# A graph network's edge stage: counting edges by source in 25 dense chunks, or in one split one-hot with three units per tile

## The chip, the core and the metric

The kernel runs on one core of one Trainium2 chip. The time is the device time of one launch in microseconds, the median of three runs. TensorE (PE) does the matmuls, VectorE (DVE), ScalarE (ACT) and GpSimd (POOL) the elementwise work; SyncE (SP) only issues transfers. Matmuls accumulate into PSUM, eight banks of 512 fp32 columns on 128 partitions. TensorE's clock has two levels, 1.2 and 2.4 GHz; a granted clock of 1.00 in the profile is the higher one.

## The reference

The input is a graph with 3125 nodes of 256 features and 50,000 edges with 64 features each, sorted by destination (about 3125 times the square of a uniform number, so low destinations have many more edges). Four graph layers follow one another: three graph convolutions, one attention layer, one layer with edge features, two more attention layers, each group ending in a sum with its input and a layer norm. Cut to what the edge stage serves:

```python
# graph convolution: messages of source rows, summed by destination
msg = h[row] * norm[:, None]
out = jax.ops.segment_sum(msg, col, num_segments=n_nodes)
...
# layer with edge features
e = jax.nn.relu(ea @ ee_w1 + ee_b1) @ ee_w2 + ee_b2
msg = x[src] + e
agg = jax.ops.segment_sum(msg, dst, num_segments=n)
```

Since all layers share the edges, the kernel first turns them into a dense matrix of counts, `A[src, dst]` = number of edges from `src` to `dst`, and sums `relu(ea @ ee_w1 + ee_b1)` by destination (the second weight can follow the sum). Every later layer is then dense.

## The kernel before

Nodes are cut into 25 blocks of 125 (`P` = 125, `NB` = 25), edges into 400 tiles of 125, two tiles to a pair (`NPAIR` = 200). `stage_windows` (L66 to L161) finds for each block of 125 destinations the first and the last pair that has an edge into it; these go through DRAM to a table `windows`, which each engine reads into registers with a register load ahead of each block (`next_window`, L213). Pairs that straddle two blocks are done in both.

`stage_edges` (L164 to L457) is one program per engine; each engine runs its own loop over blocks `b` and, inside, over the pairs `j` of the block's window, and counts finished pairs in a register `done`. The engines meet by semaphores alone. Per pair:

- SP loads the edge features `ea` (L256) into one of two slots.
- VectorE builds for each of the two tiles a one-hot of the destination within the block, `dst_hot` (L334, 125 columns), and one of the source over all 25 chunks, `src_hot` (L335, 25 x 128 columns). It then makes `r_lo` (L338), a scaled copy of the destination one-hots, `sum_hot` (L341), and the low half of the next pair's features (L316).
- ScalarE takes the relu `r_hi` of the edge layer out of PSUM (L385) and splits the next pair's features into two f16 parts (L376, L377).
- TensorE adds 25 matmuls per tile (L445), each with 128 source columns as weights and the 125 destination columns as moving data, into the 25 chunks of 125 columns that fill PSUM banks 0 to 6; then 4 matmuls that sum `r_hi` and `r_lo` by destination into `esum` (L451, L453), and the 4 matmuls of the next pair's edge layer (L425, L427).

Between blocks, ScalarE (L394) and VectorE (L351, L353, L355) copy PSUM to `a_out` and `e_out`, TensorE zeroes the banks anew (L438), POOL stores `a_out` and `e_out` (L275, L276), VectorE makes a mask from `a_out` (L324), and POOL stores it (L281). Edge stage and window stage take the first 957 us or so. What comes after reads `a_dram`, `m_dram` and `e_dram` and isn't touched by the change.

Of the kernel before, what the change touches and what calls it, by code (L numbers as in the profile page):

```python
# [12 lines left out]
F32 = mybir.dt.float32  # L13
F16 = mybir.dt.float16
BF16 = mybir.dt.bfloat16
I32 = mybir.dt.int32
ALU = mybir.AluOpType
# [4 lines left out]
P = 125  # L22
# [9 lines left out]
CENTER = 1562  # L32

# [32 lines left out]
def stage_windows(nc, k, dst):  # L66
# [5 lines left out]
    with ExitStack() as ctx:  # L72
        sb, sem = sb_of(nc, ctx), sem_of(nc, ctx)
        H = NPAIR // 2
        pairs_i = sb("pairs_i", [H, 2, 2 * P], I32)
        pairs = sb("pairs", [H, 2, 2 * P], F32)
        ext = sb("ext", [H, 4], F32)
        diag = sb("diag", [H, 4, H], F32)
# [3 lines left out]
        pair_id = sb("pair_id", [NB, 2, H], F32)  # L82
        meets = sb("meets", [NB, 2, H], F32)
        cand = sb("cand", [NB, 2, 2, H], F32)
        lohi = sb("lohi", [NB, 2], F32)
        lohi_i = sb("lohi_i", [NB, 2], I32)
        s_in, s_tab, s_diag, s_row, s_win, s_out = (sem(x) for x in (
            "w_in", "w_tables", "w_diag", "w_rows", "w_windows", "w_out"))
        rows = k.ps[0:NB, 0, 0:4 * H].rearrange("p (s h) -> p s h", s=4)
        with nc.Block() as block:  # L90
            @block.sync
            def _(sp):
                sp.dma_start(pairs_i[:], dst.rearrange("(p a e) -> p a e", a=2, e=2 * P)).then_inc(s_in, 16)
                sp.wait_ge(s_win, 1)
                sp.dma_start(k.windows_dram, lohi_i[:]).then_inc(s_out, 16)
                sp.wait_ge(s_out, 16)
                sp.dma_start(k.windows[:, 0:2 * NB], k.windows_dram.rearrange("b s -> (b s)")[None, :]).then_inc(s_out, 16)
                sp.wait_ge(s_out, 32)

            @block.gpsimd  # L100
            def _(pool):

                pool.memset(k.src_iota[:], 9999.0)
                pool.drain()
                pool.iota(k.src_iota[:, :, 0:P], pattern=[[P, NB], [1, P]], base=-CENTER, channel_multiplier=0,
                          allow_small_or_imprecise_dtypes=True)
                pool.iota(k.dst_iota[:], pattern=[[1, P]], base=0, channel_multiplier=0,
                          allow_small_or_imprecise_dtypes=True)
# [4 lines left out]
                pool.iota(pair_id[:], pattern=[[1, 2], [2, H]], base=1, channel_multiplier=0,  # L113
                          allow_small_or_imprecise_dtypes=True)
                pool.memset(k.ident[:], 0.0)
                pool.drain()
                pool.affine_select(out=k.ident[:], in_=k.ident[:], compare_op=ALU.not_equal, fill=1.0, base=0,
                                   pattern=[[-1, 128]], channel_multiplier=1)
                pool.drain().then_inc(s_tab, 1)

            @block.vector
            def _(dve):
                dve.memset(ones[:], 1.0)
                dve.memset(k.windows[:, 2 * NB:], 0)
                dve.wait_ge(s_in, 16)
                dve.tensor_copy(pairs[:], pairs_i[:])
                dve.drain()
                dve.tensor_reduce(ext[:, 0:2], pairs[:], AX.X, ALU.min)
                dve.tensor_reduce(ext[:, 2:4], pairs[:], AX.X, ALU.max)
# [3 lines left out]
                for s in range(4):  # L133
                    dve.tensor_scalar(diag[:, s, :], k.ident[0:H, 0:H], ext[:, s:s + 1], None, ALU.mult)
                dve.drain().then_inc(s_diag, 1)
                dve.wait_ge(s_row, 1)
                dve.tensor_scalar(meets[:], rows[:, 2:4, :], blk_lo[:, 0:1], None, ALU.is_ge)
                dve.drain()
                dve.scalar_tensor_tensor(meets[:], rows[:, 0:2, :], blk_hi[:, 0:1], meets[:], ALU.is_lt, ALU.mult)
                dve.drain()  # L140
                dve.scalar_tensor_tensor(cand[:, 0], pair_id[:], float(NPAIR + 1), meets[:], ALU.subtract, ALU.mult)
# [4 lines left out]
                dve.drain()  # L146

                dve.tensor_scalar(lohi[:, 0:1], lohi[:, 0:1], float(NPAIR), float(NPAIR - 1), ALU.add, ALU.min)
                dve.drain()
                dve.scalar_tensor_tensor(lohi[:, 1:2], lohi[:, 0:1], 1.0, lohi[:, 1:2], ALU.add, ALU.max)  # L150
                dve.drain()
                dve.tensor_copy(lohi_i[:], lohi[:])
                dve.drain().then_inc(s_win, 1)

            @block.tensor
            def _(pe):
                pe.wait_ge(s_diag, 1)
                for s in range(4):
                    mm = pe.matmul(rows[:, s, :], ones[:, :], diag[:, s, :], start=(s == 0), stop=True,
                                   skip_group_check=True)  # L160
# [3 lines left out]
def stage_edges(nc, k, srcT, dstT, eaT, ee_w1, ee_b1, x):  # L164
# [8 lines left out]
    with ExitStack() as ctx:  # L173
        sb, sem = sb_of(nc, ctx), sem_of(nc, ctx)
        ids_i = sb("ids_i", [P, 2, 2 * NPAIR], I32)
        src_f = sb("src_f", [P, 2 * NPAIR], F32)
        dst_f = sb("dst_f", [P, 2 * NPAIR], F32)
        dst_blk = sb("dst_blk", [P, P], F16)
        src_hot = sb("src_hot", [P, 2, NB, PAD], F16)
        dst_hot = sb("dst_hot", [P, 2, P], F16)  # L180
        sum_hot = sb("sum_hot", [P, 2, P], F16)
        ea = sb("ea", [128, 2, 2 * P], F32)
        f_hilo = sb("f_hilo", [128, 2, P], F16)
        f_low = sb("f_low", [B_LO + 1, 2, P], F16)
# [3 lines left out]
        r_hi = sb("r_hi", [P, 2, D + 1], F16)  # L188
        r_lo = sb("r_lo", [P, 2, D], F16)
# [4 lines left out]
        s_ids, s_w, s_set, s_store, s_mstore = (sem(x) for x in ("e_ids", "e_w", "e_set", "e_store", "e_mstore"))  # L194

        s_ea, s_fhi, s_flo, s_mlp, s_rhi, s_rlo, s_hot, s_acc, s_out_a, s_out_v, s_free, s_masks, s_mfree = (sem(x) for x in (
            "e_ea", "e_fhi", "e_flo", "e_mlp", "e_rhi", "e_rlo", "e_hot", "e_acc", "e_out_a", "e_out_v", "e_free", "e_masks",
            "e_mfree"))
        s_used = [sem("e_used0"), sem("e_used1")]
        s_sumhot = sem("e_sumhot")  # L200
# [4 lines left out]
        esum = k.ps[0:P, 6, 128:128 + D + 1]  # L205

        def chunk(c):
            return k.ps[:, c // 4, (c % 4) * P:(c % 4 + 1) * P]

        def next_window(eng, regs, b):  # L210

            for n, reg in enumerate(regs):
                eng.reg_load(reg, k.windows[0:1, 2 * b + n:2 * b + n + 1] if isinstance(b, int)  # L213
                             else k.windows[0:1, bass.ds(b * 2 + n, 1)])

        def window_regs(eng, name):
            regs = [eng.alloc_register(f"{name}_window_{n}") for n in ("lo", "hi")]
# [3 lines left out]
        def window(eng, regs, b):  # L221

            lo = eng.snap(regs[0], min_val=0, max_val=NPAIR - 1)
            hi = eng.snap(regs[1], min_val=1, max_val=NPAIR)
            next_window(eng, regs, b + 1)
            return lo, hi
# [3 lines left out]

        def dram(t, b):
            return t[b] if isinstance(b, int) else t[bass.ds(b, 1)].rearrange("a p n -> (a p) n")

        with nc.Block() as block:
            @block.sync
            def _(sp):
                sp.dma_start(ids_i[:, 0], srcT).then_inc(s_ids, 16)
                sp.dma_start(ids_i[:, 1], dstT).then_inc(s_ids, 16)
# [5 lines left out]

                sp.dma_start(k.xs[:], x.rearrange("(b p) d -> p b d", p=P)).then_inc(s_x, 16)
                regs = window_regs(sp, "sp")
                done = sp.alloc_register("sp_pairs")
                sp.reg_mov(done, 0)
                with sp.Fori(0, NB) as b:
                    lo, hi = window(sp, regs, b)  # L250
                    with sp.Fori(lo, hi) as j:
                        t = sp.snap(done)
                        sp.wait_ge(s_flo, t + 1)
                        sp.wait_ge(s_fhi, t * 2 + 2)
                        sp.wait_ge(s_ea, t * 16 + 16)
                        sp.dma_start(ea[:, bass.ds(t % 2, 1)].rearrange("p a e -> p (a e)"),  # L256
                                     eaT[:, bass.ds(j * (2 * P), 2 * P)]).then_inc(s_ea, 16)
                        sp.reg_add(done, done, 1)

                t = sp.snap(done)  # L260
                sp.wait_ge(s_flo, t + 1)
                sp.wait_ge(s_fhi, t * 2 + 2)
                sp.wait_ge(s_ea, t * 16 + 16)
                sp.dma_start(ea[:, bass.ds(t % 2, 1)].rearrange("p a e -> p (a e)"), eaT[:, 0:2 * P]).then_inc(s_ea, 16)
                sp.wait_ge(s_ea, t * 16 + 32)
                sp.sem_inc(s_seen, 1)
                sp.wait_ge(s_x, 16)
# [1429 lines left out]
```

## Time and profile before

| | |
|---|---|
| runs | 3532.87, 3530.33, 3533.6 us; median 3532.87 |
| profiled execution, its span | 3532.9 us |
| mean granted clock | 0.955 |
| busy in the span | PE 87%, its weight loads 68%, DVE 70%, ACT 39%, POOL 2% |
| edge stage's matmuls, L445 | 11150, 653.5 us busy |
| edge stage's wide one-hots, L335 | 446, 466.6 us busy |

Busy shares are averages over stages that differ. For one stage the windows view gives the shares of that stretch, the timeline the order of events, and the groups by line the mean duration of an instruction of one shape.
### The profile page before, as it was taken

How to read it: one execution, taken by the hardware profiler on the slowest of the kernel's cores; microseconds unless marked ns; L12 is line 12 of the kernel's file. 1: busy time of each engine (PE TensorE's matmuls, PEld its weight loads, DVE VectorE, ACT ScalarE, POOL GpSimd, SP SyncE). 2: the span in 40 equal slices, each digit the busy share in tenths (PEclk: the TensorE clock that was granted, in tenths of full speed). 3: DMA queues.
4: the chain of work that ended last, by engine and by line, in shares of the span. 5: the costliest groups of instructions: out<-in, count | busy, mean ns of one | idle time of the engine just before them, and what ended most of it. 6: DMA issues, size and time to landing. Idle time of an engine off the chain costs nothing. (4 is left out here: it accounts for less than half of the span.)

```text
span 3532.9 us, 69769 instructions
## 1 busy us (share of the span) xinstructions
PE 3059.7 (87%) x22966; PEld 2396.7 (68%) x22967; DVE 2462.4 (70%) x4800; ACT 1369.0 (39%) x2718; POOL 81.2 (2%) x91
## 2 busy tenths in 40 slices
PE   3999999999779999967888795999996789868885
PEld 3999989888746565646677463666664577747674
DVE  4999999999833232268997334665656799769995
ACT  1333333333310000125555113555554566635553
POOL 0000000001100000000000001000000000000000
PEclk9999999999989999988999897999998899979997
DMA  1112222323333333315321333100001533043411
GB/s 59 35 45 72 71 80 83 106 91 107 110 125 124 105 120 111 109 53 182 118 91 43 129 116 105 18 0 0 0 0 52 174 118 98 25 157 119 126 55 37
DMA packets 188096, 297.61 MB, mean 84 GB/s; under 512 B 27008, under 2 KB 166519, under 8 KB 188024
## 3 DMA queue, kind: packets, MB, share of 16 engines
q1 hardware_dynamic: 179624, 253.53, 23.2%
q0 software_dynamic: 8400, 43.21, 3.2%
q8 instruction: 35, 0.57, 0.1%
q14 instruction: 37, 0.30, 0.0%
HBM read 248.73 MB, written 47.96 MB: 84 GB/s over the span
## 5 line engine op out<-in xcount | busy, mean ns | idle before, releaser
L1213 PE MATMUL ps<-h_att,t_p 125*125 125x257 f32 x3750 | 860.9, 388 | 98.9 <-DVE t_p L1170 79.8
L1213 PEld LDWEIGHTS ps<-h_att,t_p 125*125 125x125 f32 x3750 | 691.1, 189 | 261.0 <-DVE t_p L1170 139.5
L445 PE MATMUL ps<-dst_hot,src_hot 125*128 125x125 f16 x11150 | 653.5, 218 | 0.9
L445 PEld LDWEIGHTS ps<-dst_hot,src_hot 125*128 125x128 f16 x11150 | 633.7, 97 | 15.8 <-DVE src_hot L335 12.8
L335 DVE TENSOR_SCALAR src_hot<-src_iota,src_f 125x3200 f16<-125x3200 f16 x446 | 466.6, 1046 | 0.0
L1067 ACT ACTIVATE t_e<-t_rrow,q 125x625 f32<-125x625 f32 x375 | 306.0, 816 | 346.1 <-DVE t_x L1158 339.1
L385 ACT ACTIVATE r_hi<-ps 125x512 f16<-125x512 f32 x223 | 134.7, 604 | 532.3 <-PE ps L427 532.3
L1170 DVE SCALAR_TENSOR_TENSOR t_p<-t_x,t_counts 125x625 f32<-125x625 f32 x375 | 302.0, 805 | 37.5 <-PE ps L1213 26.2
L1158 DVE TENSOR_TENSOR t_x<-t_e 125x625 f32<-125x625 f32 x375 | 301.1, 803 | 37.7 <-ACT t_e L1069 33.6
L627 PE MATMUL ps<-parts_a,a_ring 125*125 125x512 f16 x1250 | 282.4, 383 | 48.7 <-DMA g_bias<-in_L_gnn_b 48.7
L1069 ACT ACTIVATE t_e<-t_rrow,q_slope 125x625 f32<-125x625 f32 x375 | 300.6, 802 | 0.0
L627 PEld LDWEIGHTS ps<-parts_a,a_ring 125*125 125x125 f16 x1250 | 172.2, 138 | 148.2 <-DMA g_bias<-in_L_gnn_b 49.4
L685 DVE TENSOR_TENSOR g_z<-ps,g_z_lo 125x256 f32<-125x256 f32 x75 | 31.8, 425 | 335.1 <-ACT g_z_lo L662 335.1
L1096 DVE SCALAR_TENSOR_TENSOR m_qmax<-m_masks,q,m_qmax 125x625 f32<-125x625 bf16 x288 | 249.3, 866 | 2.7
L662 ACT ACTIVATE g_z_lo<-ps 125x256 f32<-125x256 f32 x75 | 28.8, 384 | 479.9 <-PE ps L629 479.9
L1435 ACT ACTIVATE m_ut<-ps,m_cols 128x125 f32<-128x125 f32 x400 | 145.6, 497 | 69.0 <-PE ps L1355 69.0
L627 PE MATMUL ps<-parts_c,a_ring 125*125 125x512 f16 x625 | 141.0, 383 | 33.5 <-DMA gi_eps<-in_L_gnn_eps 33.5
L1364 PE MATMUL ps<-m_w_hi,m_ut_hi 128*125 128x512 f16 x400 | 153.9, 385 | 0.4 <-ACT m_ut_hi L1435 0.3
L338 DVE SCALAR_TENSOR_TENSOR r_lo<-ps,r_hi 125x512 f16<-125x512 f32 x223 | 153.8, 690 | 0.2 <-ACT r_hi L385 0.2
L1364 PE MATMUL ps<-m_w_lo,m_ut_hi 128*125 128x512 f16 x400 | 152.6, 382 | 0.0
L425 PE MATMUL ps<-w_hi_e,f_hilo 128*125 128x256 f16 x448 | 111.9, 274 | 45.1 <-DVE f_hilo L316 45.1
L627 PE MATMUL ps<-parts_b,a_ring 125*125 125x512 f16 x625 | 141.2, 383 | 6.0 <-DMA g_bias<-in_L_gnn_b 6.0
(219 smaller groups left out, 3874.1 us busy)
## 6 DMA issues: line engine op xcount, KB each, us to landing
a_ring<-a_dram SPq DMA_DIRECT2D x100, 781.2 KB, 4.3
m_masks<-m_dram SPq DMA_DIRECT2D x75, 781.2 KB, 6.2
t_counts<-a_dram SPq DMA_DIRECT2D x75, 781.2 KB, 4.5
ea<-in_eaT SPq DMA_DIRECT2D x224, 125.0 KB, 2.1
a_dram<-a_out POOLq DMA_DIRECT2D x25, 781.2 KB, 4.6
m_dram<-m_out POOLq DMA_DIRECT2D x25, 781.2 KB, 3.8
m_w_in<-in_L_gnn_w SPq DMA_DIRECT2D x8, 512.0 KB, 5.0
xs<-in_x SPq DMA_DIRECT2D x1, 3125.0 KB
```

Source lines behind the costliest of these rows:

```text
L335: dve.tensor_scalar(src_hot[:, i], k.src_iota[0:P], src_f[:, bass.ds(j * 2 + i, 1)], None, ALU.is_equal).then_inc(s_hot, 1)
L338: dve.scalar_tensor_tensor(r_lo[:], mlp[:], 0.0, r_hi[:, :, 0:D], ALU.max, ALU.subtract).then_inc(s_rlo, 1)
L445: mm = pe.matmul(chunk(c), src_hot[:, i, c, :], dst_hot[:, i, :], start=False, stop=False, skip_group_check=True)
L627: pe.matmul(k.ps[0:P, bank, :], a_ring[0:P, i, c * P:(c + 1) * P], parts[:, c, :], start=(c == 0), stop=False)
L1067: act.activation(e[:, m, 0, :], rrow[:, 0].rearrange("p j n -> p (j n)"), ACT.Exp, bias=k.q[:, c:c + 1])
L1069: act.activation(e[:, m, 1, :], rrow[:, 1].rearrange("p j n -> p (j n)"), ACT.Exp, bias=k.q_slope[:, c:c + 1]).then_inc(s_e, 1)
L1096: dve.scalar_tensor_tensor(qmax[:], chunk(masks, c), k.q[:, c:c + 1], qmax[:], ALU.add, ALU.max).then_inc(s_max, 1)
L1158: dve.tensor_tensor(x[:, c % 2].rearrange("p j n -> p (j n)"), e[:, m, 0, :], e[:, m, 1, :], ALU.max).then_inc(s_x, 1)
L1170: dve.scalar_tensor_tensor(p[:, p_slot(c)], x[:, c % 2], 1.0, chunk(counts, c), ALU.min, ALU.mult).then_inc(s_p, 1)
L1213: mm = pe.matmul(k.ps[0:P, j, 0:D + 1], p[:, p_slot(c), j, :], k.h[:, c, :], start=(c == 0), stop=(c == NB - 1))
L1364: pe.matmul(ps_m[1][:, n, :], ut_hi[:, c, :], part_w[:, c, n * 512:(n + 1) * 512], start=(c == 0 and part_w is w2_hi), stop=False, skip_gr ...
L1435: act.activation(ut_hi[:, c, :] if high else ut[:, l, c, :], ps_u[:, c // 4, c % 4, :], ACT.Relu, bias=cols[:, 2 * l + 1, c:c + 1], scale= ...
```

## The change

Instead of one one-hot over 25 chunks of 125 sources, an edge's source is split into `src mod 125` and `src div 125`. The weights are the one-hot of the remainder, `low_hot` (125 x 128). The moving data are `marks`: 750 columns, 30 destinations times 25 chunks, with a one where the destination and the chunk are the edge's. A tile's destinations begin at a place that is a multiple of 10 within the block; 10 destinations x 25 chunks = 250 columns are one unit, half a PSUM bank, and a tile needs 3 units from its place on, so 3 matmuls of 250 columns take the place of 25 of 125. If some tile of a block spans more than its 3 units, the block is passed over 5 times with a fixed place each time (`passes`).

`stage_windows` now computes also the remainder, a combined key of chunk and destination, and per block and tile the place and its base. They go through DRAM; a row per block of `place` and `base` is loaded ahead by POOL. The edge sums are made in fp32: `dst_hot` and `r` are fp32, and 2 matmuls replace 4; `r_lo` and `sum_hot` are gone. `f_hilo`, `f_low`, `r`, `marks` and `low_hot` have two buffers, chosen by `t % 2` at run time. The next pair's edge layer stands before the edge sums on TensorE. The load of `xs` moves from SP's queue to POOL's.

The core of the diff:

```diff
@@ stage_windows: places and passes
+                whole(begin[:], begin[:], UNIT)
+                whole(end[:], end[:], UNIT)
...
+                dve.scalar_tensor_tensor(end[:], end[:], 0.5 - W // UNIT, begin[:], ALU.add, ALU.is_gt)
...
+                dve.tensor_scalar(lohi[:, 2:3], wide[:], float(PASSES - 1), 1.0, ALU.mult, ALU.add)
...
+                dve.tensor_scalar(base[:].rearrange("b h a -> b a h"), begin[:], float(UNIT), blk_lo[:, 0:1], ALU.mult, ALU.add)
@@ stage_edges: addresses
+        units = k.ps[:].rearrange("p b (u n) -> p (b u) n", u=2)
+        def one_of(tile, t, i):
+            return tile[:, bass.ds(t % 2, 1), i, :].rearrange("p a e -> p (a e)")
+        def by_chunk(first, many):
+            return (a_out[:].rearrange("p (c n) -> p c n", c=NB)[:, :, first * UNIT:(first + many) * UNIT].rearrange(
+                        "p c (u d) -> p c u d", u=many),
+                    units[:, first:first + many, 0:UNIT * NB].rearrange("p u (d c) -> p c u d", c=NB))
@@ sync and gpsimd
-                sp.dma_start(k.xs[:], x.rearrange("(b p) d -> p b d", p=P)).then_inc(s_x, 16)
+                pool.dma_start(k.xs[:], x.rearrange("(b p) d -> p b d", p=P)).then_inc(s_x, 16)
...
+                    if more:
+                        pool.dma_start(table_row(k.place, b), k.place_dram[bass.ds(b + 2, 1)]).then_inc(s_table, 16)
...
+                        pool.wait_ge(s_table, b * 32 + 64)
@@ vector, one pair
-                            dve.tensor_scalar(dst_hot[:, i, :], dst_blk[:], dst_f[:, bass.ds(j * 2 + i, 1)], None, ALU.is_equal)
-                            dve.tensor_scalar(src_hot[:, i], k.src_iota[0:P], src_f[:, bass.ds(j * 2 + i, 1)], None,
-                                              ALU.is_equal).then_inc(s_hot, 1)
...
+                                dve.tensor_scalar(one_of(low_hot, t, i), k.low_iota[:], k.low[:, tile], None, ALU.is_equal)
+                                dve.tensor_scalar(one_of(marks, t, i),
+                                                  k.t_iota[:, bass.ds(n, 1)].rearrange("p a w c -> p (a w c)"),
+                                                  table_row(k.base, b)[:, tile],
+                                                  k.key[:, int(half == "high"), tile], ALU.add, ALU.is_equal).then_inc(s_marks, 1)
@@ tensor, one pair
-                            for c in range(NB):
-                                mm = pe.matmul(chunk(c), src_hot[:, i, c, :], dst_hot[:, i, :], start=False, stop=False,
-                                               skip_group_check=True)
...
+                    with pe.Fori(0, passes) as n:
+                        pe.reg_load(shift, k.shift[0:1, bass.ds(n, 1)])
+                        with pe.Fori(lo, hi) as j:
+                            t = pe.snap(done)
+                            for i in range(2):
+                                pe.reg_load(places[i], table_row(k.place, b)[:, bass.ds(j * 2 + i, 1)])
+                                pe.reg_add(places[i], places[i], shift)
+                            for i in range(2):
+                                place = pe.snap(places[i], min_val=0, max_val=LAST)
+                                pe.wait_ge(s_marks, t * 2 + (i + 1))
+                                for u in range(W // UNIT):
+                                    mm = pe.matmul(units[:, bass.ds(place + u, 1), 0:UNIT * NB].rearrange("p a n -> p (a n)"),
+                                                   one_of(low_hot, t, i),
+                                                   one_of(marks, t, i)[:, u * UNIT * NB:(u + 1) * UNIT * NB], start=False,
+                                                   stop=False, skip_group_check=True)
+                            mm.then_inc(s_used, 1)
+                            edge_mlp(t, 1)
+                            pe.wait_ge(s_hot, t + 1)
+                            for i in range(2):
+                                mm = pe.matmul(esum, dst_hot[:, i, :], one_of(r, t, i), start=False, stop=False,
+                                               skip_group_check=True)
```

```order
L441 ISA
L445 MATMUL ps<-dst_hot,src_hot 128x125 x25
L443 REGISTER_ALU
L445 MATMUL ps<-dst_hot,src_hot 128x125 x25
L448 REGISTER_ALU
L449 REGISTER_ALU
L451 MATMUL ps<-r_hi,sum_hot 125x257
L453 MATMUL ps<-r_lo,sum_hot 125x256
...
L455 ISA
L425 MATMUL ps<-w_hi_e,f_hilo 125x256
...
L440 REGISTER_ALU
L440 COMPARE_AND_BRANCH
```

And after, for the first of the two tiles; here the ISA and REGISTER_ALU rows between the matmuls of L568 compute the addresses in `units`, `low_hot` and `marks`:

```order
L559 ISA
L562 REGISTER_ALU
L562 TENSOR_LOAD place
L563 ISA
L562 TENSOR_LOAD place
...
L568 ISA x2
L568 MATMUL ps<-marks,low_hot 128x250
L568 ISA
L568 REGISTER_ALU
L568 MATMUL ps<-marks,low_hot 128x250
...
L565 ISA
...
L579 ISA
```

Before, 25 matmuls follow one another without anything between them. Now each matmul of a tile has register instructions ahead of it, and two register loads of `place` stand at the pair's head; the second tile repeats what stands here from L568 on, the edge layer and the edge sums have one such instruction ahead of each matmul.

VectorE's program for one pair before:

```order
L334 ISA
L334 TENSOR_SCALAR dst_hot<-dst_blk,dst_f 125x125
L335 REGISTER_ALU
L335 TENSOR_SCALAR src_hot<-src_iota,src_f 125x3200
...
L338 SCALAR_TENSOR_TENSOR r_lo<-ps,r_hi 125x512
...
L341 TENSOR_SCALAR sum_hot<-dst_hot 125x250
...
L316 SCALAR_TENSOR_TENSOR f_hilo<-ea,f_hilo 64x250
...
L329 COMPARE_AND_BRANCH
```

And after:

```order
L436 REGISTER_ALU
L439 ISA
L439 REGISTER_ALU
L439 TENSOR_SCALAR low_hot<-low_iota,low 125x128
L440 ISA x2
L440 TENSOR_SCALAR marks<-t_iota,base,key 125x750
...
L440 TENSOR_SCALAR marks<-t_iota,base,key 125x750
...
L418 SCALAR_TENSOR_TENSOR f_hilo<-ea,f_hilo 64x250
...
L447 TENSOR_SCALAR dst_hot<-dst_row,dst_f 125x125
...
L432 COMPARE_AND_BRANCH
```

The rows left out repeat those shown for the second tile or wait for semaphores. The two 3200-wide passes, `r_lo` and `sum_hot` are gone; `low_hot` and `marks` have come, and the destination one-hots moved behind the features.

## Rows read from the trace of the kernel before

**Rows 1.** The page's busy time, share of the span and instructions by engine.

```profile
PE 3059.7 (87%) x22966; PEld 2396.7 (68%) x22967; DVE 2462.4 (70%) x4800; ACT 1369.0 (39%) x2718; POOL 81.2 (2%) x91
```

**Rows 2.** Windows view, 100 to 200 us: sum, busy by engine, PEclk, DMA, GB/s.

```profile
100.00:200.00 100.00, 100.00 (x1586) 99.61 (x1584) 97.35 (x192) 32.35 (x82) 0.00 (x0) 1.00 0.13 35
```

**Rows 3.** Timeline of PE's weight loads, one pair: start us, us, engine, line, operands.

```profile
158.56 0.13 PEld L451 LDWEIGHTS ps<-r_hi,sum_hot 125*125 125x125 f16 x1
158.62 0.14 PEld L453 LDWEIGHTS ps<-r_lo,sum_hot 125*125 125x125 f16 x1
158.73 0.14 PEld L451 LDWEIGHTS ps<-r_hi,sum_hot 125*125 125x125 f16 x1
...
162.22 0.14 PEld L451 LDWEIGHTS ps<-r_hi,sum_hot 125*125 125x125 f16 x1
```

**Rows 4.** Groups by line and form, VectorE, edge stage: count, busy us, mean ns.

```profile
L335 DVE TENSOR_SCALAR src_hot<-src_iota,src_f 125x3200 f16<-125x3200 f16 x446 | 466.6, 1046 | 0.0
...
L334 DVE TENSOR_SCALAR dst_hot<-dst_blk,dst_f 125x125 f16<-125x125 f16 x446 | 113.9, 255 | 16.4 <-PE ps L445 1.6 <-issue 1.2
...
L316 DVE SCALAR_TENSOR_TENSOR f_hilo<-ea,f_hilo 64x250 f16<-64x250 f16 x224 | 93.5, 417 | 34.5 <-ACT f_low L377 27.6
```

**Rows 5.** Line L445, weight loads: ns min/median/max, first and last start us.

```profile
L445 PEld LDWEIGHTS ps<-dst_hot,src_hot x11150: 95/97/152, 60.2 to 954.3; 125*128 125x128 f16 x200
```

**Rows 6.** The page's costliest groups, two lines of a later stage.

```profile
L1213 PE MATMUL ps<-h_att,t_p 125*125 125x257 f32 x3750 | 860.9, 388 | 98.9 <-DVE t_p L1170 79.8
...
L1158 DVE TENSOR_TENSOR t_x<-t_e 125x625 f32<-125x625 f32 x375 | 301.1, 803 | 37.7 <-ACT t_e L1069 33.6
```

**Rows 7.** PE's sequencer by line, end of the block at 910 to 912 us.

```profile
L440 PEldq ALU_OP  x2: 32/32/32, 910.7 to 917.7; - x2
L440 PEldq COMPARE_BRANCH  x2: 76/142/207, 910.8 to 917.8; - x2
...
L431 PEldq ALU_OP  x1: 36/36/36, 910.9 to 910.9; - x1
L431 PEldq COMPARE_BRANCH  x1: 216/216/216, 911.0 to 911.0; - x1
L431 PEldq FUSED_REGOPS  x1: 160/160/160, 911.3 to 911.3; - x1
...
L213 PEldq TENSOR_LOAD <-windows x2: 299/304/308, 911.5 to 912.0; - x2
L213 PEldq FUSED_REGOPS  x1: 51/51/51, 911.9 to 911.9; - x1
```

**Rows 8.** Register instructions by line, whole span; L256 with its transfers' landing.

```profile
L441 PEldq FUSED_REGOPS  x223: 50/50/56, 57.9 to 950.6; - x112
...
L455 PEldq FUSED_REGOPS  x223: 85/85/90, 62.8 to 953.7; - x112
...
L807 ACTq FUSED_REGOPS  x40: 74/74/94, 1555.4 to 2739.4; - x40
...
L256 SPq FUSED_REGOPS  x223: 110/112/134, 24.9 to 943.1; - x112
...
DMA to landing us min/median/max: 2.0/2.1/29.6
```

**Rows 9.** Timeline of the turn from one block to the next, 911 to 918 us.

```profile
911.16 0.14 PEld L451 LDWEIGHTS ps<-r_hi,sum_hot 125*125 125x125 f16 x1
...
912.19 1.89 ACT L394 CAST a_out<-ps 128x1000 f16<-128x1000 f32 x2 [2.34 <-DVEq L325]
912.27 1.20 DVE L351 CAST a_out<-ps 128x1000 f16<-128x1000 f32 x1 [0.24 <-issue]
...
918.15 0.13 PEld L451 LDWEIGHTS ps<-r_hi,sum_hot 125*125 125x125 f16 x1
```

**Rows 10.** Timeline of the start, 0 to 60 us.

```profile
11.35 0.41 DVE L137 TENSOR_SCALAR meets<-ps,blk_lo 25x200 f32<-25x200 f32 x1 [1.65 <-PE ps L159]
...
22.27 0.27 SPq L245 DMA_DIRECT2D xs<-in_x  x1
```

More of the change, by code:

```diff
@@ L121, in _, with whole @@
+                pool.iota(k.shift[:, PASSES - 1:PASSES], pattern=[[0, 1]], base=LAST, channel_multiplier=0)
             @block.vector
             def _(dve):
+                def whole(out, x, many):
+                    dve.tensor_scalar(out, x, (many - 1) / -2.0, 1.0 / many, ALU.add, ALU.mult)
+                    dve.drain()
+                    dve.tensor_scalar(out, out, MAGIC, None, ALU.add)
+                    dve.drain()
+                    dve.tensor_scalar(out, out, MAGIC, None, ALU.subtract)
@@ L130, in _ @@
+                dve.tensor_reduce(ext[:, 1], tiles[:], AX.X, ALU.max)
                 dve.wait_ge(s_tab, 1)
@@ L157, in _, with stage_edges @@
                 pe.wait_ge(s_diag, 1)
-                for s in range(4):
-                    mm = pe.matmul(rows[:, s, :], ones[:, :], diag[:, s, :], start=(s == 0), stop=True,
-                                   skip_group_check=True)
+                for s in range(2):
+                    for a in range(A):
+                        mm = pe.matmul(rows[:, s, a, :], ones[:, :], diag[:, s, a, :], start=(a == 0), stop=True,
+                                       skip_group_check=True)
                 mm.then_inc(s_row, 1)
-def stage_edges(nc, k, srcT, dstT, eaT, ee_w1, ee_b1, x):
+def stage_edges(nc, k, eaT, ee_w1, ee_b1, x):
     SCALE = 16.0
@@ L283, in _ @@
                     pool.sem_inc(s_mfree, 1)
+                with pool.Fori(0, NB - 2) as b:
+                    body(b, True)
+                for b in range(NB - 2, NB):
+                    body(b, False)
+                pool.wait_ge(s_x, 16)
             @block.vector
@@ L325, in masks @@
                     dve.drain().then_inc(s_masks, 1)
-                def body(b, first=False):
-                    lo, hi = window(dve, regs, b)
-                    with dve.Fori(lo, hi) as j:
-                        t = dve.snap(done)
-                        for i in range(2):
-                            dve.wait_ge(s_used[i], t + 1)
-                            dve.wait_ge(s_sumhot, t + 1)
-                            dve.tensor_scalar(dst_hot[:, i, :], dst_blk[:], dst_f[:, bass.ds(j * 2 + i, 1)], None, ALU.is_equal)
-                            dve.tensor_scalar(src_hot[:, i], k.src_iota[0:P], src_f[:, bass.ds(j * 2 + i, 1)], None,
-                                              ALU.is_equal).then_inc(s_hot, 1)
-                        dve.wait_ge(s_rhi, t + 1)
-                        dve.scalar_tensor_tensor(r_lo[:], mlp[:], 0.0, r_hi[:, :, 0:D], ALU.max,
-                                                 ALU.subtract).then_inc(s_rlo, 1)
-                        dve.wait_ge(s_hot, t * 2 + 2)
-                        dve.tensor_scalar(sum_hot[:], dst_hot[:], 1.0, None, ALU.mult).then_inc(s_sumhot, 1)
-                        dve.reg_add(done, done, 1)
-                        low_features(dve.snap(done))
-                    dve.tensor_scalar(dst_blk[:], dst_blk[:], float(P), None, ALU.add)
@@ L345, in body @@
                     dve.drain()
-                    if not first:
+                    dve.tensor_scalar(dst_row[:, 0], dst_row[:, 0], float(P), None, ALU.add)
+                    dve.drain()
+                    if half != "begin":
                         masks(b - 1)
@@ L419, in _, with edge_mlp, body @@
                 pe.reg_mov(done, 0)
-                def edge_mlp(t):
-                    pe.wait_ge(s_flo, t + 3)
+                places = [pe.alloc_register(f"pe_place{i}") for i in range(2)]
+                shift = pe.alloc_register("pe_shift")
+                def edge_mlp(t, n):
+                    pe.wait_ge(s_flo, t + (3 + n))
+                    if n == 1:
+                        pe.wait_ge(s_r, t + 1)
                     for i in range(2):
-                        pe.matmul(mlp[:, i], f_hilo[:, i, :], w_hi[:], start=True, stop=False,
+                        pe.matmul(mlp[:, i], one_of(f_hilo, t + n, i), w_hi[:], start=True, stop=False,
                                   skip_group_check=True)
-                        pe.matmul(mlp[:, i], f_low[:, i, :], w_low[0:B_LO + 1], start=False, stop=True,
-                                  skip_group_check=True).then_inc(s_mlp, 1)
-                edge_mlp(pe.snap(done))
-                with pe.Fori(0, NB) as b:
-                    lo, hi = window(pe, regs, b)
+                        mm = pe.matmul(mlp[:, i], one_of(f_low, t + n, i), w_low[0:B_LO + 1], start=False, stop=True,
+                                       skip_group_check=True)
+                    mm.then_inc(s_mlp, 1)
+                def body(b, begin=False):
+                    lo, hi, passes = window(pe, regs, b)
+                    if not begin:
+                        pe.wait_ge(s_tabled, b)
                     for bank in range(7):
@@ L459, in in_steps @@
+                edge_mlp(pe.snap(done), 0)
+                body(0, begin=True)
+                with pe.Fori(1, NB) as b:
+                    body(b)
 def in_steps(eng, step, tail):
```

342 lines of the change are left out of this document (205 added, 137 removed).

## Prediction

> **What bounds the kernel now.** I read the busy shares, then the windows, then the timeline of one pair, then the single register instructions at the end of a block. [rows 1] give TensorE the largest share. In the stretch of 100 to 200 us, inside the edge stage, [rows 2] show PE busy 100%, its weight loads 99.6% and VectorE 97%, at granted clock 1.00 (2.4 GHz). So both engines are nearly full and PE never waits. [rows 3] give the period of a pair of edge tiles: the first `r_hi` weight load stands at 158.56 and again at 162.22 us, 3.66 us apart. L335 ran 446 times, two for a pair, so there are 223 pairs [rows 4]: 223 x 3.66 = 816 us of the 3532.9 us span. The rest of the edge stage is the start (first one-hot weight load at 60.2 us, [rows 5]) and the turn from block to block. The change touches nothing behind the edge stage, and no later stage waits for anything else of it.
>
> **What the change removes.** For a pair, 50 matmuls of 125 columns become 6 of 250. On VectorE two 3200-wide one-hots (1.046 us each), `r_lo` and `sum_hot` go; two 128-wide and two 750-wide one-hots come, and `dst_hot` is fp32. On the array the new work is small. The four f16 esum matmuls of 256 or 257 columns stand 0.11 us apart in [rows 3] (158.62, 158.73), so 6 + 4 such matmuls take 1.1 us. The two fp32 esum matmuls have the shape of L1213, where a matmul is two records of 860.9 / 3750 = 0.23 us [rows 6]: 2 x 2 x 0.23 = 0.92 us. Sum 2.0 us, against 3.66 before. VectorE: no row shows a one-hot on 16-bit integers with two column operands. From below it is on the line between the 125-wide (0.255 us) and the 3200-wide one-hot: 0.42 us for 750. From above it runs at the rate of the 625-wide fp32 L1158 (0.803 us): 0.96 us. With 4 x 0.255 for the small ones and 0.42 for L316 [rows 4, 6], VectorE needs 2.3 to 3.4 us. I take the upper end, since the operand types are new. Neither engine would be the limit.
>
> **What it adds: register work on PE's sequencer.** Before, a pair on PE had 4 ALU steps, 2 fused register instructions and a branch among 58 matmuls with fixed addresses. After, matmul addresses depend on `t % 2`, on `place` and on `u`, so the order shows 15 rows ISA, two of them "x2" (17 fused register instructions), 9 REGISTER_ALU, 2 TENSOR_LOAD and a branch for only 12 matmuls. They are dealt with one after another, and the matmuls behind them are not issued before.
>
> The price is in [rows 7], at the end of a block: ALU 910.7, branch 910.8, ALU 910.9, branch 911.0, fused 911.3, load 911.5, fused 911.9, load 912.0. Seven steps take 1.3 us; their durations are 32 + 76 + 36 + 216 + 160 + 308 + 51 ns = 0.88 us, so 0.06 us lie behind each. The Trainium skill's "Perfetto Trace Analysis", section Sequencer-only Instruction, says that a profile shows only the execution of such an instruction, and neither its fetch nor what follows; by the durations alone the sum below would be 2.8 us and PE still faster than before, by the spacing it is not. The spacing is what the trace measures.
>
> Durations of fused instructions [rows 7, 8]: 50 to 85 ns with three operations, 160 with seven, 74 with six, 112 with six and a modulo. The built program has 2 with two operations, 4 with three, 3 with four, 1 with five, 6 with six (one with a modulo), 1 with seven. Two operations I take at 40 ns, four at 70, five at 110, interpolated: 2 x 40 + 4 x 50 + 3 x 70 + 110 + 5 x 74 + 112 + 165 = 1.25 us. With 9 ALU x 0.032 = 0.29, 2 loads x 0.30 = 0.60, a taken branch 0.21, and 29 x 0.06 = 1.74 of spacing, that is 4.09 us. Issuing the 12 matmuls I take at 0.035 each, 0.41; no row shows it, and the estimate lies midway between nothing and the 0.06 of a step. Together **4.5 us for a pair**. Bounds: with every fused instruction at the shortest row, 50 ns, no cost of issuing and 0.05 spacing 3.4 us; with every one at 85 and 0.07 spacing 5.0 us. Weighed by their kinds I hold 4.1 to 5.0 for likely.
>
> This time is not hidden: the array's 2.0 us and VectorE's 3.4 lie beside it, and with it as the longest nothing else waits. I checked each wait on PE against it. `s_marks` has two buffers, `s_r` is free about 3 us ahead (r needs the mlp of the pair before, then one pass of ScalarE), `s_hot` about 2.5 us ahead. The `ea` load needs about 2.1 us from issue to landing [rows 8] and is asked for a pair ahead. Were the array at 1.2 GHz, its 2.0 us would be 4.0 and still lie beside the 4.5.
>
> Pairs: 223 x (4.50 - 3.66) = +187 us; the 41 pairs of block 0 have one ALU step and two fused operations less (about 0.15 us), -6: **+181 us**. Sorted destinations let every tile of these inputs fit its 30, which I worked out from the reference's inputs, so `passes` is 1 everywhere and 223 pairs stay.
>
> **The turn between blocks.** Before: from esum to esum 911.16 to 918.15, 6.99 us, 3.3 more than a period [rows 9]. There the copies bound (1.89 us for two on ScalarE, 1.20 for L351 on VectorE, then the first one-hots). Now PE's registers run beside the copies: two branches not taken, two ALUs, one branch taken, a 7-operation instruction, three loads instead of two, 2.5 us until the zeroing; behind it another load for `shift` before the normal head of a pair. I get 5.1 us against a normal 1.9 from the loop's end, 3.2 more than a period: 0 change. If reading PSUM in the new order doubles ScalarE's two copies, +1.9 x 24 = +45 us. VectorE's mask pass moves ahead of the last esum and is covered by it. The two table loads on POOL's queue make its chain of stores longer, roughly 12 to 14 us; a block takes at least 4 x 4.5 + 3, so it has cover. Queued behind `wait(s_table)` is only the store of the masks.
>
> **The start.** In `stage_windows` VectorE gets some 30 more steps on 400 columns; L137 takes 0.41 for 200 [rows 10], so 0.3 to 0.6 each, partly beside PE: +11 us. On the other side `xs` leaves SP's queue. Before, the first `ea` was issued at 24.9 us behind `xs` (22.27) and needed 29.6 us to land [rows 8, 10]. `xs` now stands on POOL's queue behind the tables of block 1. If the queues share the engines, `ea` lands within 5 us: -25 and -2 for ids that are loaded earlier. The Trainium skill, "Trainium Kernel Development and Optimization", section Key Constraints, says that transfers from SP's and POOL's queues run on the same 16 engines and interleave; by it the start gains, by the one row here (a single queue, in order) nothing is gained and 10 us are lost. Between +10 and -20 I take -14.
>
> **Sum.** 3532.9 + 181 + 0 - 14 = 3700 us. It is made against the span of the profiled execution, 3532.9; the median of the three runs is 3532.87, so nothing has to be converted.
>
> **Rivals.**
> 1. *The registers hide (faster).* If the sequencer works off fused instructions while others run, or faster than at a block's end, the pair falls to the next limit: VectorE at up to 3.4 us or the array at 2.0, say 2.9 with hand-overs. 223 x (2.9 - 3.66) - 14 = -183: 3350. It decides from a period below 3.72. For it: [rows 7] are branches and window loads, not address arithmetic. Against it: eight instructions in a row show the same spacing, and PE's own idle time ahead of the next block is of that kind. 12%.
> 2. *Matmuls with addresses in registers are dear to issue.* No matmul of the edge stage before has one. At 0.06 for each of 24 weight loads and matmuls instead of 0.41 in all, a pair takes 5.5: 223 x 1.84 - 14 - 6 = +390, 3920. Against: VectorE's one-hots before take an address from a register too, and it is 97% busy. 8%.
> 3. *Copies in the new order or the loads of tables become the turn's limit*: +45 us on the forecast, 3745; within its range.
> 4. *It does not what it says*: a block with five passes multiplies its pairs; excluded by the inputs. 0%.
>
> **How the numbers follow.** Forecast (4.1 to 5.0 us, 3605 to 3840): 77%; rival 1: 12%; rival 2: 8%; a period near 3.72, where start and pairs cancel: 3%. What a measurement can tell from no change is 0.2%, 7 us. So faster 0.12, same 0.03, slower 0.85. The range 3605 to 3840 leaves out rivals 1 and 2.
>
> **What would show it.** In the changed profile the first esum weight loads stand 4.5 us apart; PE's array is busy under 55% of the edge stage and VectorE under 75%; idle time ahead of the marks matmuls is put down to "issue", not to VectorE; the fused instructions of L568 number 8 for a pair at about 75 ns. The first marks matmul stands near 46 us. Wrong would be a period under 4.1 us, PE waiting for `marks` from VectorE, or `ea` landings on the path.

## The result, and the profile after

The changed kernel takes 3710.5 us, median of four runs (3708.4 to 3711.2), against 3531.8 for the kernel before beside it: ratio 1.0505, interval 1.049 to 1.052. The forecast was 3700. The profiled execution has a span of 3708.4 us, 175.5 more than before.

Busy time and the stretch of 100 to 200 us in the kernel after (columns as in [rows 1, 2]):

```profile
PE 3041.1 (82%) x13162; PEld 2017.2 (54%) x13163; DVE 2177.2 (59%) x4831; ACT 1392.4 (38%) x2718; POOL 91.0 (2%) x145
```

```profile
100.00:200.00 100.00, 80.53 (x338) 43.14 (x338) 52.38 (x169) 31.46 (x72) 0.00 (x0) 0.91 0.12 31
```

Both full engines of [rows 2] have come down: weight loads from 99.6 to 43%, VectorE from 97 to 52%, and the stretch holds 338 matmuls in place of 1586. Yet fewer pairs pass. The granted clock is 0.91 where it was 1.00; PE now has gaps.

One pair of PE's weight loads after (timeline; answers to [rows 3]):

```profile
304.14 0.73 PEld L576 LDWEIGHTS ps<-r_e,dst_hot 125*125 125x125 f32 x4
306.38 0.32 PEld L568 LDWEIGHTS ps<-marks,low_hot 125*128 x2 [1.51 <-issue]
306.84 0.10 PEld L568 LDWEIGHTS ps<-marks,low_hot 125*128 x1
307.23 0.10 PEld L568 LDWEIGHTS ps<-marks,low_hot 125*128 x1 [0.29 <-issue]
307.49 0.34 PEld L568 LDWEIGHTS ps<-marks,low_hot 125*128 x2 [0.17 <-issue]
...
308.60 0.73 PEld L576 LDWEIGHTS ps<-r_e,dst_hot 125*125 125x125 f32 x4
```

The edge sums stand at 304.14 and 308.60: 4.46 us for a pair, 3.66 before. Ahead of the first marks matmul PE's weight loads stand still for 1.51 us, ahead of others 0.17 to 0.29, and each time they wait for nothing that the profile shows ("issue"). What PE does there are sequencer instructions, by line, three pairs around 300 to 310 us (the last line over the whole span; columns as in [rows 7]):

```profile
L559 PEldq COMPARE_BRANCH  x3: 208/208/208, 300.0 to 308.9; - x3
L559 PEldq FUSED_REGOPS  x3: 204/204/204, 300.2 to 309.1; - x3
...
L562 PEldq TENSOR_LOAD <-place x5: 296/300/310, 300.6 to 309.5; - x5
L562 PEldq ALU_OP  x3: 36/36/36, 300.5 to 309.4; - x3
...
L563 PEldq FUSED_REGOPS  x5: 56/127/128, 301.0 to 309.8; - x5
...
L568 PEldq FUSED_REGOPS  x1784: 51/74/130, 50.8 to 1134.5; - x199
```

8 x 223 = 1784 fused instructions of L568 at 74 ns are there, as the prediction said. Over one pair (from 300.23 us) the 29 durations sum to 2.42 us, and 0.059 us lie behind each: 1.71. Together 4.13 of the 4.43 us; the 12 matmuls take the rest, 0.02 to 0.03 each. What PE's matmuls waited for between 60 and 1120 us (total us, times, longest):

```profile
PE ps L568 <- issue: 132.7, 147, 1.1
PE ps L555 <- ACT a_out L508: 44.7, 24, 2.6
PE ps L568 <- DVE marks L440: 11.5, 15, 1.1
PE ps L540 <- DVE f_hilo L418: 7.6, 3, 2.6
```

VectorE's marks ended a wait of the marks matmuls 15 times, 11.5 us in all, "issue" 132.7 us: PE waits for itself.

### The profile page after: what moved, and what is told of

The parts are those of the page before. It is cut to its first block and busy times, and to the rows that moved or that the text cites. A ratio compares the mean times of both kernels' runs of the same rounds, so it can differ in the third digit from the quotient of the medians.

```text
span 3708.4 us, 57263 instructions
## 1 busy us (share of the span) xinstructions
PE 3041.1 (82%) x13162; PEld 2017.2 (54%) x13163; DVE 2177.2 (59%) x4831; ACT 1392.4 (38%) x2718; POOL 91.0 (2%) x145
## 5 line engine op out<-in xcount | busy, mean ns | idle before, releaser
L568 PE MATMUL ps<-marks,low_hot 125*128 x1338 | 350.7, 298 | 166.6 <-issue 135.1
L568 PEld LDWEIGHTS ps<-marks,low_hot 125*128 x1338 | 131.4, 98 | 455.3 <-issue 351.5
L500 ACT ACTIVATE r_e<-ps 125x512 f32 x223 | 132.8, 595 | 544.0 <-PE ps L542 543.9
L576 PE MATMUL ps<-r_e,dst_hot 125*125 x892 | 313.5, 485 | 0.0
L447 DVE TENSOR_SCALAR dst_hot<-dst_row,dst_f 125x125 f32 x446 | 107.2, 283 | 305.8 <-PE ps L576 304.9
L440 DVE TENSOR_SCALAR marks<-t_iota,base,key x446 | 212.4, 476 | 37.1 <-issue 36.6
L576 PEld LDWEIGHTS ps<-r_e,dst_hot 125*125 125x125 f32 x892 | 187.8, 233 | 26.8
L540 PE MATMUL ps<-w_hi_e,f_hilo 128*125 128x256 f16 x448 | 139.3, 331 | 62.8 <-DVE f_hilo L418 43.9
L439 DVE TENSOR_SCALAR low_hot<-low_iota,low 125x128 f16 x446 | 111.9, 251 | 91.8 <-issue 90.2
```

The lines of the kernel that those rows point to most:

```text
L440: dve.tensor_scalar(one_of(marks, t, i), k.t_iota[:, bass.ds(n, 1)].rearrange("p a w c -> p (a w c)"), table_row(k.base, b)[:, tile], k.ke ...
L540: pe.matmul(mlp[:, i], one_of(f_hilo, t + n, i), w_hi[:], start=True, stop=False, skip_group_check=True)
L568: mm = pe.matmul(units[:, bass.ds(place + u, 1), 0:UNIT * NB].rearrange("p a n -> p (a n)"), one_of(low_hot, t, i), one_of(marks, t, i)[:, ...
L576: mm = pe.matmul(esum, dst_hot[:, i, :], one_of(r, t, i), start=False, stop=False, skip_group_check=True)
```

## Experiments

Theory: PE works off its register instructions one after another, and they set the period. Rival A: the array does, at the clock it is granted. Rival B: the chain from TensorE over ScalarE and VectorE back does.

**e1_more_loads**, two register loads for a pair whose value nobody uses:

```diff
+                            for _ in range(2):
+                                pe.reg_load(spare, k.shift[0:1, 0:1])
```

> Two more register loads stand on PE for each pair, behind the marks matmuls; nothing uses what they load. Theory (PE's register instructions are worked off one after another and set the period): each adds its 0.30 us and 0.06 of spacing, 0.72 us for a pair, 223 x 0.72 = +160 us, 3870 us in all, period 5.15 us. Rival A (the array, at the clock it is granted, sets the period) and rival B (the chain TensorE, ScalarE, VectorE and back sets it): the loads lie beside it, +0 to +30 us.

3709.4 us, no change, and no verdict: the trace holds 446 loads of `place`, 25 of `shift` and 78 of `windows`, as after, and none of the added ones, whose value nothing uses. What ran is the changed kernel once more.

**e8_reload_shift**, the same dose with loads that are used:

```diff
+                                pe.reg_load(shift, k.shift[0:1, bass.ds(n, 1)])
                                 pe.reg_add(places[i], places[i], shift)
```

> The register load of shift, once for a pass before, stands ahead of each tile's addition: two more register loads for a pair, and the built program holds them. Theory (PE's register instructions in a row set the period): 2 x (0.30 + 0.06) = 0.72 us for a pair, 223 x 0.72 = +160 us, 3870 us, period near 5.15. Rivals (array; VectorE's chain): they lie beside other work, within 30 us of 3710.

3885.2 us, ratio 1.100 (1.098 to 1.102): +175. The added loads, and two successive edge sums of one execution:

```profile
L563 PEldq TENSOR_LOAD <-shift x446: 297/307/903, 49.4 to 1303.2; - x149
```

```profile
306.61 1.40 PEld L577 LDWEIGHTS ps<-r_e,dst_hot 125*125 125x125 f32 x4
...
311.62 0.73 PEld L577 LDWEIGHTS ps<-r_e,dst_hot 125*125 125x125 f32 x4
```

Behind block 0 a pair takes 5.20 us in the mean (nearly all 5.17 to 5.22), 0.75 more than the 4.45 after: the dose comes back whole. Rivals A and B fall.

**e2_half_columns**, the array's part:

```diff
...
-                                                   one_of(marks, t, i)[:, u * UNIT * NB:(u + 1) * UNIT * NB], start=False,
+                                                   one_of(marks, t, i)[:, u * UNIT * NB:u * UNIT * NB + UNIT * NB // 2], start=False,
...
```

> The marks matmuls move 125 of their 250 columns, so half of the destinations are not counted; every count and edge sum begins at 1.25 instead of 0, so that no node is without a neighbour. Theory: PE's registers set the period, so no change, within 10 us of 3710. Rival A (the array): 6 x 125 columns less for a pair, 0.31 us at 2.4 GHz and 0.63 at 1.2, 70 to 140 us faster.

3715.0 us: not faster, with the same median period (4.46 in both). Its clock in the stretch is lower still, 0.81 by the windows view (columns as in [rows 2]), and the period doesn't follow it:

```profile
100.00:200.00 100.00, 80.17 (x336) 46.62 (x336) 52.30 (x168) 31.46 (x72) 0.00 (x0) 0.81 0.11 31
```

**e4_more_marks**, VectorE's part: a second, unread copy of each tile's marks.

```diff
+                                dve.tensor_scalar(one_of(idle_marks, t, i),
+                                                  k.t_iota[:, bass.ds(n, 1)].rearrange("p a w c -> p (a w c)"),
+                                                  table_row(k.base, b)[:, tile],
+                                                  k.key[:, int(half == "high"), tile], ALU.add, ALU.is_equal)
```

> VectorE makes each tile's marks a second time, into a tile that nobody reads: +0.95 us busy for a pair, 2.6 to 3.5 us. Theory: hidden beside PE's 4.4 us, within 15 us of 3710; the gaps ahead of VectorE's steps shrink. Rival B (VectorE's chain sets the period): 223 x 0.95 = +212 us.

3718.3 us, 8 more for 212 us of work. VectorE is 72% busy in the same stretch, 52% after:

```profile
100.00:200.00 100.00, 81.95 (x337) 44.07 (x336) 71.70 (x219) 31.38 (x72) 0.00 (x0) 0.88 0.12 31
```

**e3_fixed_place**, the places out, all matmuls kept:

```diff
-                                pe.reg_load(places[i], table_row(k.place, b)[:, bass.ds(j * 2 + i, 1)])
-                                pe.reg_add(places[i], places[i], shift)
...
-                                    mm = pe.matmul(units[:, bass.ds(place + u, 1), 0:UNIT * NB].rearrange("p a n -> p (a n)"),
+                                    mm = pe.matmul(units[:, 3 * i + u, 0:UNIT * NB],
```

> The places are left out: the two register loads for a pair, their additions and the address arithmetic in PSUM go, and the marks go to fixed units (counts are wrong); every count and edge sum begins at 1.25 instead of 0. Matmuls, VectorE and ScalarE do as much as in the changed kernel. Theory: 19 register instructions are left of 29, 1.1 us of durations, 1.1 of spacing and 0.25 for the matmuls, 2.5 us; then VectorE with its gaps is next at 2.8 to 3.1 us, 223 x 1.4 = 310 us less, 3400 us. Rivals A and B: the period stays near 4.4, 3690 to 3710 us.

3361.3 us, ratio 0.952 (0.949 to 0.955): 349 us less than after, and 39 under what was expected, since VectorE doesn't hold the pair at 2.8 us or more. The median period is 2.54: 19 register instructions (1.11), the 0.059 behind each (1.12) and the matmuls (0.3). The matmuls' waits for "issue" are gone, though the weight loads still show 111 us of them, in 353 gaps (waits of PE, 60 to 780 us):

```profile
PE ps L564 <- DVE marks L440: 35.3, 23, 2.3
PE ps L540 <- DVE f_hilo L418: 24.8, 24, 3.0
PE ps L564 <- issue: 0.3, 1, 0.3
```

So the matmuls, VectorE and ScalarE of the change fit in 2.5 us; the other 1.9 of the 4.45 are the places and the addresses that follow from them.

**e6_xs_on_sp** and **e5_xs_late**, the start:

```diff
-                pool.dma_start(k.xs[:], x.rearrange("(b p) d -> p b d", p=P)).then_inc(s_x, 16)
+                sp.dma_start(k.xs[:], x.rearrange("(b p) d -> p b d", p=P)).then_inc(s_x, 16)
```

> The load of xs goes back to SP's queue, ahead of the first load of edge features, as in the kernel before. Theory (a queue moves in order, two queues share the engines): the first features land some 25 us after their issue instead of 7, the later two pairs don't wait, +18 - 5 = +13 us, 3723 us. If the queue makes no difference, 3710.

```diff
-                with pool.Fori(0, NB - 2) as b:
+                body(0, True)
+                pool.dma_start(k.xs[:], x.rearrange("(b p) d -> p b d", p=P)).then_inc(s_x, 16)
+                with pool.Fori(1, NB - 2) as b:
```

> The load of xs stands on POOL's queue behind the stores of block 0 instead of ahead of the edge stage. If xs slows the first loads of edge features: the first features land in 2 us instead of 7, the first three periods fall from 6.7 to 4.2 us, 3 x 2.4 + 4 = 11 us less, 3698 us. If something else holds the first pairs (the tables, VectorE's set-up), no change, 3710.

e6: 3721.8 us (1.0543, 1.053 to 1.056), 11 more than after, where 13 was expected. e5: 3709.8 (1.0503), no change, where 3698 was expected. First features after, in e6 and in e5 (timelines: SP's loads, ScalarE's first use):

```profile
38.77 21.36 SPq L338 DMA_DIRECT2D ea<-in_eaT  x4
...
45.71 0.41 ACT L488 ACTIVATE f_hilo<-ea  x1 [11.04 <-DMA ea<-in_eaT]
```

```profile
38.43 36.19 SPq L339 DMA_DIRECT2D ea<-in_eaT  x5
67.07 0.41 ACT L488 ACTIVATE f_hilo<-ea  x1 [33.11 <-DMA ea<-in_eaT]
```

```profile
37.89 35.39 SPq L338 DMA_DIRECT2D ea<-in_eaT  x11
40.28 0.41 ACT L491 ACTIVATE f_hilo<-ea  x1 [6.50 <-DMA ea<-in_eaT]
```

Behind `xs` in one queue the first features come 29 us after their issue, beside it 7, without it 2.4. e5 has its first edge sums done 7.4 us sooner and its fourth 15 us, and pays it back: `xs` then moves in block 1, and the turn there takes 11.0 us and four pairs 6.7 to 7.2. While the 3125 KB move, a load of features takes up to 8.7 us wherever that is.

**e7_store_behind**, the turn: the store of the masks behind the stores of the next block.

```diff
-                    pool.wait_ge(s_masks, b + 1)
...
+                    if not isinstance(b, int) or b > 0:
+                        store_masks(b - 1)
```

> POOL stores the masks of a block behind the next block's a_out and e_out instead of ahead of them, so that no store moves data while PE loads the next window's registers. If the store slows register loads: they take 0.30 us each instead of up to 0.9, a turn is 0.7 us shorter, 24 x 0.7 = 17 us less, 3693 us. If the copies out of PSUM slow them or something else bounds the turn: loads as slow as before, or no change, 3710.

3723.2 us (1.0543, 1.053 to 1.056): 13 more than after, where 17 less was expected. The turns did get shorter, 8.19 us in place of 8.45, and PE's loads of the windows are back at 0.30. Register loads after (all blocks) and in e7, of the windows and of `place`:

```profile
L281 PEldq TENSOR_LOAD <-windows x78: 294/340/917, 41.6 to 1116.9; - x78
```

```profile
L281 PEldq TENSOR_LOAD <-windows x78: 294/300/503, 41.1 to 1123.0; - x78
...
L570 PEldq TENSOR_LOAD <-place x446: 295/300/934, 49.3 to 1139.1; - x149
```

But the store now moves its data among the pairs: 22 of them take 4.9 to 5.5 us, their loads of `place` up to 0.93. That loses 13 us for the 6 won. The other 6 or 7 lie behind the edge stage, where the stores of the last two blocks' masks now follow one another; this part wasn't tried by itself, and other executions differ there by as much, so its cause stays open. The store does slow the loads, but it is not all that lengthens the turns (more on that below), and the remedy moved the slow loads among the pairs.

**e9_two_pairs** and **e10_all**, fewer register instructions. Loops of two pairs with fixed buffers (on PE; VectorE and ScalarE alike), and in e10 `xs` in pieces and a semaphore for each buffer of the edge features:

```diff
-                        with pe.Fori(lo, hi) as j:
+                        with pe.Fori(lo, hi - 1, 2) as j:
                             t = pe.snap(done)
+                            for s in range(2):
...
-                                                   one_of(low_hot, t, i),
+                                                       one_of(low_hot, s, i),
```

```diff
+                    pool.dma_start(k.xs[:, b, :] if isinstance(b, int) else
+                                   k.xs[:, bass.ds(b, 1), :].rearrange("p a d -> p (a d)"),
+                                   x[b * P:(b + 1) * P] if isinstance(b, int) else x[bass.ds(b * P, P)]).then_inc(s_x, 16)
```

> The pair loops of TensorE, VectorE and ScalarE do two pairs in a round, each with its own fixed buffers; windows are made even (11 of the 25 blocks get a pair more, 234 in all, whose one-hots are empty). Nothing else changes: places are still loaded, PSUM units still addressed from a register. Theory: PE keeps 31 register instructions for two pairs in place of 58, 3.0 us of durations, 1.8 of spacing, 0.5 for 24 matmuls: 2.65 us for a pair. VectorE needs 2.6 and its gaps, so 2.7 to 2.9; 234 pairs, turns near 8: 3400 us, 3370 to 3450. Rival A (the array sets the period): 234 x 4.4 and the turns, 3755.

> As e9_two_pairs, and xs comes in 25 pieces, one with each block's stores on POOL's queue, and the edge features have a semaphore for each of their two buffers, so that one load is issued while the other is in flight. If xs as one transfer costs 10 us of late features wherever it stands, and in e9 the features are late now and then at a period of 2.7: 15 to 40 us less than e9_two_pairs, 3375 us. If pieces cost as much in all: as e9.

e9: 3382.2 us, ratio 0.957 (0.956 to 0.959). e10: 3356.6, ratio 0.950 (0.949 to 0.952), faster than both kernels: 5% under the one before. A round of two pairs takes 5.25 us in the median of either, 2.63 for a pair, where 2.65 was the sum of registers. The 31 register instructions of a round in the trace, 3.06 us and 0.059 behind each, are still 4.89 of the 5.25. In e10 the matmuls' gaps for "issue" have nearly gone (the weight loads show 145 us of them); what the matmuls wait for now is VectorE's marks and, at the turns, ScalarE's copies (waits of PE, 60 to 780 us):

```profile
PE ps L588 <- DVE marks L457: 67.8, 85, 1.6
PE ps L574 <- ACT a_out L526: 33.6, 48, 1.1
PE ps L559 <- ACT r_e L518: 7.1, 9, 1.2
PE ps L588 <- issue: 3.9, 7, 1.7
```

Of the 27 us by which e10's span is shorter than e9's, 7 lie ahead of the first edge sums, 13 in the next three pairs, and 7 behind the edge stage, where executions differ by as much. The pairs between take the same.

## Why the prediction was right, point by point

- **The period.** Forecast 4.50 us, measured 4.45 in the mean of the 157 pairs behind block 0 (nearly all 4.42 to 4.48). Durations were worked out at 2.35 us (1.25 + 0.29 + 0.60 + 0.21), measured 2.42; spacing 1.74, measured 1.71; the matmuls 0.41, measured about 0.3. That the spacing of [rows 7] holds for address arithmetic too, which rival 1 doubted, is read from the instructions of L568 themselves, and e3, which takes ten instructions out, and e8, which adds two loads, show that it is paid. The Trainium skill's "Perfetto Trace Analysis", section Sequencer-only Instruction, warns that a profile shows only the execution of such instructions; by that alone 2.8 us came out, and the trace bears out the warning with 0.059 us behind each.
- **Block 0** was mis-sized: its pairs take 4.16 us in the mean, 0.3 below the others and not 0.15. The trace has 28 register instructions there instead of 29, one ALU step less, and the same 17 fused ones, not two fewer; but with a fixed table row those at the head of the pair are shorter (0.07 for 0.20 us at L559). In all the pairs cost 222 x (4.396 - 3.655) = +165 us, where +181 was forecast.
- **The turn** was forecast unchanged and costs +18. It takes 8.45 us in the mean of 24 turns, 4.05 over a period, against 3.31. A third register load for each window was counted. That loads slow down was not, and the lower clock was weighed for the pairs alone and not for the turn. The loads of two turns after (first the one behind block 0, where no masks are stored yet), and the store in the second:

```profile
L281 PEldq TENSOR_LOAD <-windows x3: 300/302/304, 230.4 to 231.4; - x3
```

```profile
L281 PEldq TENSOR_LOAD <-windows x3: 301/544/903, 917.0 to 918.2; - x3
```

```profile
916.52 0.56 POOL L379 DMA_DIRECT2D m_dram<-m_out  x1 [24.16 <-DVEq L427]
916.87 1.92 ACT L508 CAST a_out<-ps 128x1000 f16<-128x1000 f32 x2 [4.23 <-PE ps L576]
```

  The two copies of the new order are as fast as before (1.92 us, [rows 9] have 1.89), so rival 3's first half falls; its other half, late loads, came in another form than that of tables.

  The copies begin when the last edge sums are done, and the zeroing of the banks stands behind the copies. Before, the granted clock is 1.00 in the first 2 us of all 24 turns. After, it is 1.00 in 14 turns, which take 8.22 us in the mean, and between 0.50 and 0.52 (1.2 GHz) in 10, which take 8.78. Last edge sums and zeroing of a turn of each kind (timeline), and the clock there (windows view, columns as in [rows 2]):

```profile
229.43 1.10 PE L576 MATMUL ps<-r_e,dst_hot 125*125 x4
...
231.83 1.96 PE L555 MATMUL ps<-zero_e 125*128 125x512 f16 x7 [1.29 <-ACT a_out L508]
```

```profile
313.07 1.86 PE L576 MATMUL ps<-r_e,dst_hot 125*125 x4
...
316.38 3.17 PE L555 MATMUL ps<-zero_e 125*128 125x512 f16 x7 [1.45 <-ACT a_out L508]
```

```profile
229.60:231.60 2.00, 0.93 (x4) 0.47 (x3) 1.03 (x1) 1.03 (x2) 0.00 (x0) 1.00 0.00 0
313.20:315.20 2.00, 1.73 (x5) 0.81 (x4) 0.23 (x1) 0.24 (x1) 0.05 (x1) 0.52 0.72 300
```

  In e7, where the loads of the windows take 0.30, turns of the same two kinds take 7.86 us (16) and 8.86 (8): the slow loads cost 0.36 us a turn at the higher clock and nothing at the lower. An estimate from these means: of the 18 us, 10 x 0.92 = 9 are the clock, 14 x 0.36 = 5 the slow loads, and 4 are left for the longer program of the turn. No run changed the clock alone.
- **The start** was forecast at -14 and gives nothing. The first pair ends 7.3 us sooner (55.5 for 62.8), but the next three periods are 6.7 us, +6.9 over the mean period, since `xs` on another queue still slows the features. The term left out that a transfer beside others lasts through several pairs. The rule cited from "Trainium Kernel Development and Optimization", section Key Constraints, of the Trainium skill, that the queues share the engines, agrees with the trace (7 us beside `xs`, 29 behind it), and it cuts both ways.
- **The rest** of the program, untouched, took 6.6 us less in this execution; over the executions of the experiments it varies between 2569 and 2580 us, so no effect can be read from it.

165 + 18 - 0.4 - 6.6 = 176 against a measured 175.5. In the forecast of +167 the pairs were 16 us too high, the turn 18 and the start 14 too low, and the rest of the program took 7 less: that the time came within 10 us of the forecast is partly luck. The mechanism is not: PE's register instructions set the period, and their sum, worked out beforehand, was 0.05 us off.

Of the signs that the prediction named, the first marks matmul stands at 51.5 us and not near 46 (it stands at 46.1 in e5, without `xs` beside the features). One sign of being wrong came true for the first pairs: there the landings of `ea` were on the path. And one sign was mistaken: PE's matmuls are "busy" for 80% of the stretch and not under 55%. The lower clock is only part of that, for in the window of 150 to 160 us, at granted clock 1.00, they are busy for 78%: a marks matmul's record lasts 0.27 us or more there and the next begins 0.25 us behind it, so that the records close up over the register instructions between them. The weight loads (43%) are the better witness.

## What to carry to other kernels

Before replacing many fixed matmuls by few addressed ones, count the register instructions that the engine's own sequencer must work off for each: here 29 of them, at their durations and 0.06 us apiece, outweighed 46 fewer matmuls. Buffers chosen by a counter modulo two cost such arithmetic at every use; a loop of two rounds with fixed buffers takes it out (e9: -328 us). A transfer moved from one place to another still slows what runs beside it. In e10, where it was cut into pieces, the features were no longer late at the start and the later pairs lost nothing; there the features were also asked for earlier, and the two weren't tried apart. A lower clock that costs the loop nothing can still cost at its end, where the next step waits for the array.

## What the runs showed of the hardware

- Register loads take 0.30 us, and at the longest 0.89 to 0.92 on PE, ScalarE and VectorE while a 781 KB store of the masks moves its data: in the kernel after, 68 of the 71 loads of the edge stage over 0.5 us begin 0.9 to 2.6 us behind the issue of such a store (e7 moved the slow loads along with the store).
- Each register instruction on PE that another one follows has 0.058 to 0.061 us behind it, alike for an address, a wait's value, a load and a branch.
- With the gaps, PE's granted clock in the stretch fell from 1.00 to 0.91 (0.81 in e2). That cost the pairs nothing: behind block 0 after, those at a granted clock under 0.6 take 4.46 us, those over 0.9 take 4.45. It did cost at the turns, 8.78 us for 8.22, since there the copies wait for the array's last sums. In e2 the turns take 8.63 us in the mean, 0.18 more than after, which is 4.3 of the 4.5 us by which e2 is longer.
